# A four-layer transformer on one core: the bf16 parts of queries and keys get a buffer of their own

**Trace summary.** The page is one execution under the profiler, slowest core; times in us unless marked ns, Lnnn a source line. Parts: engine busy times, 40 slices in busy tenths (PEclk is TensorE's granted clock), DMA queues, the critical chain, the costliest instruction groups (busy, mean ns, idle before and its releaser), DMA issues.

```text
span 1191.6 us, 22083 instructions
## 1 busy us (share of the span) xinstructions
PE 985.0 (83%) x7533; PEld 658.3 (55%) x7620; DVE 731.1 (61%) x1964; ACT 692.6 (58%) x1604; POOL 449.0 (38%) x672
## 2 busy tenths in 40 slices
PE   4377889898879898789788898798896889789768
PEld 2244555556446556547555576466574547557545
DVE  4468783564844846954773557746748854774750
ACT  1356666463655773765656557576665665766732
POOL 8000020000160174644035003954747554884820
PEclk9589999999899999989999999999898899989989
DMA  7848412405051274654643226557374367944700
GB/s 216 215 116 191 92 39 79 97 1 142 23 135 49 68 200 126 160 160 159 161 86 94 61 89 169 194 176 195 111 197 146 101 204 202 232 153 137 234 1 18
DMA packets 118114, 155.83 MB, mean 131 GB/s; under 512 B 12717, under 2 KB 80685, under 8 KB 118005
## 3 DMA queue, kind: packets, MB, share of 16 engines
q1 hardware_dynamic: 111748, 146.26, 44.8%
q10 hardware_dynamic: 4256, 4.19, 1.4%
q0 software_dynamic: 2000, 3.97, 1.3%
HBM read 135.51 MB, written 18.88 MB: 130 GB/s over the span
## 4 chain that ended last, share of the span: by engine, by line
PE 42%; DVE 22%; ACT 13%; issue 9%; DMA 5%; POOL 4%; SPq 3%; another core or an unknown queue 1%; ACTq 0%; DVEq 0%; POOLq 0%
PE bank L1240 14%; PE bank L1229 6%; PE bank L1314 6%; PE bank L1195 4%; DVE bias L1085 4%; PE bank L1328 4%; POOL bias L738 4%; DVE mrow L1079 3%; DMA k_parts<-gT 3%; SPq L572 3%; PE bank L1296 3%; ACT gT L815 3%; ACT bias L767 2%; DVE stats L936 2%; ACT L815 2%
## 5 line engine op out<-in xcount | busy, mean ns | idle before, releaser
L738 POOL TENSOR_TENSOR bias<-bias,negmask 128x256 f32<-128x256 f32 x512 | 336.4, 689 | 263.4 <-DMA bias<-in_fside_Bx16xSxS 257.5
L767 ACT ACTIVATE bias<-bias,mrow 128x512 f32<-128x512 f32 x256 | 184.1, 719 | 206.0 <-DVE mrow L1085 204.4
L1085 DVE CUSTOM_DVE_ANT_0 bias<-bank,bias 128x512 f32<-128x512 f32 x256 | 175.3, 687 | 188.2 <-PE bank L1296 103.1
L764 ACT ACTIVATE prob<-bank,mrow 128x128 f32<-128x128 f32 (+3 forms) x256 | 134.9, 527 | 195.0 <-DVE mrow L1079 193.4
L1079 DVE TENSOR_REDUCE mrow<-bank 128x1 f32<-128x128 f32 (+3 forms) x256 | 124.3, 486 | 179.4 <-PE bank L1299 178.2
L1314 PE MATMUL bank<-ident,bias 128*128 128x128 f32 x1024 | 162.8, 283 | 67.6 <-ACT pT L775 48.7
L1296 PE MATMUL bank<-ks,qs 128*128 128x512 bf16 (+3 forms) x425 | 146.9, 346 | 68.5 <-ACT prob L764 36.3
L1229 PE MATMUL bank<-hT,w 128*128 128x512 f32 x384 | 185.8, 615 | 11.5 <-ACT gT L815 9.5
L1314 PEld LDWEIGHTS bank<-ident,bias 128*128 128x128 f32 x1024 | 124.0, 145 | 127.0 <-ACT bias L767 74.3
L1240 PE MATMUL bank<-w,gT 128*128 128x256 f32 x768 | 174.3, 381 | 0.0
L1240 PEld LDWEIGHTS bank<-w,gT 128*128 128x128 f32 x768 | 142.5, 190 | 20.2 <-issue 2.7
(11 more groups left out here) (152 smaller groups left out, 1131.0 us busy)
## 6 DMA issues: line engine op xcount, KB each, us to landing
bias<-in_fside_Bx16xSxS SPq DMA_DIRECT2D x128, 512.0 KB, 4.5
w<-in_L_cond_W SPq DMA_DIRECT2D x16, 1024.0 KB, 5.5
qs<-q_parts SPq DMA_DIRECT2D x30, 384.0 KB, 10.0
ks<-k_parts SPq DMA_DIRECT2D x30, 384.0 KB, 10.6
q_parts<-gT SPq DMA_DIRECT2D x80, 128.0 KB
k_parts<-gT SPq DMA_DIRECT2D x48, 128.0 KB
w<-in_L_cond_Wi SPq DMA_DIRECT2D x4, 1024.0 KB, 5.0
w<-in_L_cond_Wo SPq DMA_DIRECT2D x4, 1024.0 KB, 5.7
```

What stands on the lines that cost most here:

```text
L738: pool.tensor_tensor(b_n, b_n, negmask[:, t, keys], ALU.add).then_inc(masked, 1)
L764: act.activation(prob_of(U), score_bank[U % 2][:, 0:n], ACT.Exp, bias=mrow[:, U % ROW_RING:U % ROW_RING + 1], accum_out=rsum[:, U % ROW_RI ...
L767: act.activation(prob_of(U), prob_of(U), ACT.Exp, scale=-1.0, bias=mrow[:, U % ROW_RING:U % ROW_RING + 1], accum_out=rsum[:, U % ROW_RING: ...
L1085: v.tensor_tensor_reduce(out=prob_of(U), in0=score_bank[U % 2][:], in1=prob_of(U), scale=-1.0, scalar=3e38, op0=ALU.add, op1=ALU.min, accu ...
```

**Starting point.**

- median of 3 runs: 1195.24 us (1194.58 to 1197.21)
- the profiled execution's own time: 1193.52 us
- its span: 1191.6 us
- PE (TensorE matmul) busy: 985.0 us, 83%
- DVE (VectorE) busy: 731.1 us, 61%
- ACT (ScalarE) busy: 692.6 us, 58%
- POOL (GpSimd) busy: 449.0 us, 38%
- mean bandwidth: 131 GB/s
- granted TensorE clock, mean: 0.954
- share of the chain by engine: PE 42%, DVE 22%, ACT 13%, issue 9%, DMA 5%

**Task.**

```python
# layer 0, per sequence (pre-norm, causal)
h = layernorm(x) * gamma1 + beta1
Q, K, V = h @ Wq + bq, h @ Wk + bk, h @ Wv + bv
ctx = softmax(where(causal, Q @ K.T / 4, -inf)) @ V        # 16 heads
x1 = x + ctx @ Wo + bo
ff = gelu((layernorm(x1) * gamma2 + beta2) @ W1 + b1) @ W2 + b2
x = x + gate * (x1 + ff - x)
# layer 1: adapter with an expert matrix picked per sequence, then layernorm
# layer 2: y = layernorm(x + gelu(x @ Wi[e] + bi[e]) @ Wo[e] + bo[e])
# layer 3: adaptive norm; attention with a bias of (16, 512, 512) per sequence
x = layernorm(x) * (1 + scale) + shift
x = x + softmax(where(mask, -inf, Q @ K.T / 4 + attention_bias)) @ V @ Wo + bo
x = x + gelu2((layernorm(x) * g2 + beta2) @ W1 + b1) @ W2 + b2
```

**Modification.** The four tiles of parts become tiles of their own, 12 KB per partition. The leftovers stay in slices 6 and 7 of `gT`. The wait of the first gelu for the stores is dropped; the seventh gelu, which writes slice 6, waits until the last `lo` part has been computed from the leftovers. A few small tiles are laid out together, which changes only their addresses.

```diff
@@ -348,12 +348,14 @@
         wk = [sb(f"wk{l}", [P, ND, D]) for l in range(2)]
         wv = [sb(f"wv{l}", [P, ND, D]) for l in range(2)]
         wo = [sb(f"wo{l}", [P, ND, D]) for l in range(2)]
-        bqk = [sb(f"bqk{l}", [P, 4]) for l in range(2)]
+        bqk_all = sb("bqk_all", [P, 2, 4])
+        bqk = [bqk_all[:, l, :] for l in range(2)]
         bv = [sb(f"bv{l}", [P, D]) for l in range(2)]
         bo = [sb(f"bo{l}", [P, D]) for l in range(2)]
         b2 = [sb(f"b2_{l}", [P, D]) for l in range(2)]
         b1 = [sb(f"b1_{l}", [P, NF]) for l in range(3)]
-        norm_w = [sb(f"norm_w{l}", [P, 4]) for l in range(3)]
+        norm_all = sb("norm_all", [P, 3, 4])
+        norm_w = [norm_all[:, l, :] for l in range(3)]
         w1 = sb("w1", [P, ND, F])
         w2 = sb("w2", [P, NF, D])
         down_t = sb("down_t", [P, ND, A])
@@ -389,15 +391,14 @@
         spread = sb("spread", [P, 2 * P])
         ctxn = sb("ctxn", [P, ND, S])
 
-        parts = [gT[:, 0:6, :].rearrange("p n t -> p (n t)").bitcast(BF16)[:, 3 * S * i:3 * S * (i + 1)]
-                 .rearrange("p (n t) -> p n t", t=S) for i in range(4)]
+        parts = [sb(f"parts{i}", [P, 3, S], BF16) for i in range(4)]
         rest = [gT[:, 6 + i, :] for i in range(2)]
         aT = gT[0:A, 0, :]
         eT = sb("eT", [A + 1, S])
         stats = sb("stats", [P, NT, 6])
         mv = sb("mv", [P, NT, 2])
-        rstd = sb("rstd", [P, NT])
-        nwt = sb("nwt", [P, 3, NT])
+        norm_rows_t = sb("norm_rows_t", [P, 4, NT])
+        rstd, nwt = norm_rows_t[:, 0, :], norm_rows_t[:, 1:4, :]
 
 
         scratch = bias[:].rearrange("p r h k -> p (r h) k")
@@ -806,9 +807,8 @@
 
             def gelu(s, f, j):
                 n = FFN[s, f]
-                if j == 0:
-                    for i in range(4):
-                        act.wait_ge(parts_out[i], 16 * (PARTS_K if i % 2 else PARTS_Q) * QKV_BEFORE[s, f])
+                if j == 6:
+                    act.wait_ge(lo_done, 4 * QKV_BEFORE[s, f])
                 if f == 1 and j == 0:
                     act.wait_ge(rows_in, 16 * ROW_LOADS * (s + 1))
                 act.wait_ge(f1_psum, NF * n + j + 1)
@@ -940,7 +940,7 @@
             def rsqrt(s, k, i):
 
 
-                var, bits, guess, sq = nwt[:, 0, :], nwt[:, 1, :], rstd[:], nwt[:, 2, :]
+                var, bits, guess, sq = nwt[:, 0, :], nwt[:, 1, :], rstd, nwt[:, 2, :]
                 v.wait_ge(vec, chain[0] if i else count[0])
                 if i == 0:
                     for t in range(NT):
```

**After the run.** New time over old: 0.9867, so faster.

The changed kernel took 1181.58 us (median of 4 runs, 1179.4 to 1184.4) against 1196.22 us before (median of 4, 1194.58 to 1197.92). The ratio is 0.9867, with a 95% interval of 0.9837 to 0.9896: 1.3% faster, where 0.7% was forecast (1187.0 us, range 1181.0 to 1192.5 us). The forecast was made against a median of 1195.24 us, so its range begins at a ratio of 0.9881; 1181.58 us lies inside the range in microseconds, and 0.9867 just outside it as a ratio. The difference of the medians is 14.6 us; the interval allows 12.4 to 19.5 us. The profiled execution took 1181.24 us with a span of 1179.4 us.

What follows compares the result with a forecast made beforehand. ScalarE's 13.2 us of standing for the stores was taken as the ceiling; less 2 for the late bias, 2 for the first stretch and 1 to 2 for full queues, about 8 us were left: 1187.0 us, range 1181.0 to 1192.5 us.

Steps and rivals of the forecast that it cites:

- The 31 us of store landings in the chain: Six store landings in the chain of waits, about 31 us together; said not to be the gain, since ScalarE mostly had work.
- ScalarE's 13.2 us of standing are the ceiling: ScalarE's five stops for the stores, 3.7 us the longest: at most 13.2 us return, unless shifts elsewhere add to it.
- The 5 us of discounts: Taken off the 13.2 us: 2 for the late bias, 2 for the first stretch, 1 to 2 for full queues.
- The late bias: Stretch at 500 us, GpSimd masking from 520.65 us: the bias becomes the next bound, taking back perhaps 2 of 3.46 us.
- TensorE's busy share: Six stretches around the stops, TensorE idle 21 of 87 us; the first, idle 1.25 us, can return about 1 us only.
- Full queues: Queues said to be full anyway, no place given: 1 to 2 us of the 13.2 us do not come back.
- the way to no change: Freed ScalarE waits as long for VectorE or a bias; ends at 1195 us, or 1197 us; within 0.2% had chance 0.09.

**Why the prediction had the sign right and the size too small.**

Two words are used below. The lead is how much earlier a unit's row maximum on VectorE begins in the changed kernel than in the other one; a step is the growth of the lead across one stop, from the last unit before it to the first at which it is constant again, at most four units behind.

**The main cause: the first gelu of a feed-forward no longer waits for the stores of the bf16 parts.** Before the change ScalarE stood for them five times, 1.24, 3.69, 3.46, 2.31 and 2.52 us, 13.2 us in all. The change takes these away and gave 14.6 us (1196.22 to 1181.58 us). With the parts in their own buffers but the waits kept, the kernel took 1200.91 us: all of the gain was gone, so it comes from the wait and not from the buffers or their addresses. In the traced pair the five stops gave 14.9 us (their idle time, and 1.7 us of a half clock behind the second), of which a lead of 12.8 us was left at the last unit. That the medians differ by nearly the same 14.6 us is in part luck.

**"The 31 us of store landings in the chain are not the gain; ScalarE's 13.2 us of standing are the ceiling."** The first half was right. The chain also walks through landings during which ScalarE had work: the landing that ended at 776 us (4.21 us in the chain) made ScalarE stand for only 0.72 us, and for a matmul at that, and gave a step of 0.7 us. The second half was a fair estimate, but no ceiling for the stops: they gave back 14.9 us. For the whole kernel it is not shown to have been passed, since the interval of the ratio allows 12.4 to 19.5 us.

**"Of the 13.2 us, 5 are lost again: 2 where the bias is late, 2 at the first stop, 1 to 2 in queues that were full anyway."** This is the step that failed. Unit by unit, the lead of the changed kernel grows at the five stops by 1.2, 5.4, 3.5, 2.3 and 2.5 us, 14.9 us in all. Each stop gave back its idle time to within 0.03 us, and the second one more; none lost anything. The 5 us of discounts measured 0, and that is why about 8 us were forecast. They went wrong in three ways.

- *The late bias.* GpSimd began to mask it at 520.65 us before and at 517.13 us after, 3.5 us earlier, because SyncE issues these loads right behind the stores (513.58 and 510.00 us). The units came 8.1 us earlier, so the late bias did catch up, but it was not the last thing that was waited for: GpSimd masks four units ahead of VectorE, and the step was the full 3.5 us. VectorE's only wait for GpSimd there, 1.35 us at 528.98 us, replaced one of 1.35 us for TensorE. With the wait put back at this place alone, the units fell back by 5.1 us for 4.71 us of standing, and VectorE stood 6.82 us for a matmul while the bias was already being masked. An engine that has just waited long for its input says nothing on whether anyone needs its output.
- *TensorE's busy share.* I took a stretch in which TensorE is idle for 1.25 of 12 us as a sign that it can return about 1 us, and then booked a loss of 2 us at a stop that only cost 1.24 us. The deduction was larger than the stop, which gave back 1.2 us. Nor is the idle time of a stretch a bound on what a stop in it costs: around the second stop TensorE was idle for 4.65 us, and the step was 5.4 us.
- *Full queues.* The last 1 to 2 us had no row behind them.

**What I left out: the clock behind a stop.** At the stop of 3.69 us TensorE stood as long, fell to 1.2 GHz and stayed there for 6.8 us, so four hidden matmuls took 3.78 us where they take 1.98 us in the changed kernel; the step was 5.4 us. With the wait put back there alone the step was again 5.4 us, at a granted clock of 0.63. With TensorE kept busy through the same stop the clock stayed at 1.00, and the step was only 0.5 us above ScalarE's idle time instead of 1.4 us. The traces of all kernels of this case hold 27 stops of over 0.5 us ahead of a first gelu with attention units still to come. They fall into groups by what TensorE's clock did within 5 us behind them; "extra" is the step, against the changed kernel, less ScalarE's idle time:

| half-clock stretch behind the stop | stops | ScalarE stood, us | extra, us |
|---|---|---|---|
| none | 18 | 0.65 to 3.46 | 0 within 0.03 |
| none, TensorE kept busy | 1 | 4.31 | 0.5 |
| 3.4 us | 4 | 3.35 to 4.71 | 0.2 to 0.5 |
| 6.8 us | 4 | 3.69 to 4.29 | 1.4 to 1.7 |

So where no half clock follows, a stop costs ScalarE's idle time and nothing else, and the extra is the larger the longer the half-clock stretch is. Where the 0.5 us of the one stop with TensorE kept busy come from is not shown.

This extra is not a gain over the whole kernel in the traces, though: the half-clock stretches add up to 111 us before and 114 us after. In the fourth attention the changed kernel has 3.4 us of it at 405 us, where the kernel before has none, and two stretches of 3.4 us from 463 us on, where the kernel before has one; close behind these places, by 416 and by 486 us of the kernel before, it loses 1.3 and 2.2 us of its lead. Of the eight traces only three have the stretch at the first place: the changed kernel, the kernel with the wait put back at the late bias alone, and the kernel before with the small tiles laid out together. All three fall back there by 1.3 us against each of the five without it. That the clock is the cause of this loss fits the traces and was not tested by an experiment of its own.

**"The freed ScalarE waits as long for VectorE or for a bias" (the way to no change).** It did not: ScalarE's waits for VectorE's row maxima went from 397.8 to 399.7 us. VectorE's waits for a masked bias went from 12.3 to 19.1 us in the profiled pair, in single waits of up to 2.9 us. Whether that took time back is not shown: the one behind the third stop only replaced an equal wait for TensorE, and with single waits put back such waits added up to 12.7 and 14.0 us.

**Parts that don't add up.** Taking the waits away from a kernel that already has its own buffers is worth 1200.91 - 1181.58 = 19.3 us by medians of different sessions, more than the 14.6 us of the whole change, since moving the parts with the waits kept cost 5.3 us (ratio 1.0051, interval 1.0030 to 1.0072). In the trace of that kernel, an output store whose issue blocked ScalarE for 3.41 us was a part of it: placed three ticks later, the store was issued in at most 0.44 us, and the kernel took 1198.66 us, still 3.7 us more than the kernel before in the same session (ratio 1.0035, interval 1.0021 to 1.0049). The two intervals overlap, so how much the store costs is not settled. The small tiles laid out together cost nothing by themselves (ratio 0.9993). The remaining 0.35% was not found.

**What to carry to other kernels.**

Price a removed wait by the idle time of the engine that holds it, stop by stop, and not by the length of the transfer in the chain. Take a discount only where a row shows that the next engine in line would then wait for something else: compare when the late input is ready with when it is used, not how long its engine stood. If TensorE stands for some microseconds behind the stop, look at the granted clock after it; here the return was up to 1.7 us larger than the idle time at such a place, and half-clock stretches elsewhere may take it back.

**What was not expected of the hardware.**

- A stop of 3.7 to 3.9 us on TensorE was followed by 6.8 us at half its clock, in the kernel before and again with the one wait put back; with TensorE kept busy by repeated matmuls through such a stop of ScalarE, full clock was kept. A stop of 3.77 us at another place was followed by only 3.4 us at half clock and cost 0.35 us beyond ScalarE's idle time, not 1.4 to 1.7 us.
- The issue of a store of 512 KB from ScalarE's queue takes 0.38 to 0.44 us in nearly all cases, and once took 3.41 us, with ScalarE idle for 2.74 us of it. What held it up is not shown. SyncE's issues of the parts' stores, mostly 0.57 us, took up to 2.60 us in the stretch from 500 to 522 us of the kernel before, where the DMA share was 0.93.
- The last of the stores of 128 KB landed 4.13 to 6.36 us after its issue began. The Trainium skill (DMA: Bandwidth & Descriptors, Anatomy of one DMA) gives about 2.0 us and the bytes at 436 GB/s for one transfer on another issue path, 2.3 us for 128 KB as an estimate. These traces show more, with eight stores issued in a row and other loads under way.
